# The picks for TensorE's gathers compared from int32 sources in place of float16 ones

**Profile.** The page is one execution under the profiler, slowest core; times in us unless marked ns, Lnnn a source line. Parts: engine busy times, 40 slices in busy tenths (PEclk is TensorE's granted clock), DMA queues, the critical chain, the costliest instruction groups (busy, mean ns, idle before and its releaser), DMA issues.

```text
span 953.4 us, 20755 instructions
## 1 busy us (share of the span) xinstructions
PE 811.9 (85%) x6980; PEld 618.2 (65%) x7089; DVE 577.5 (61%) x2439; ACT 150.7 (16%) x341; POOL 692.1 (73%) x714
## 2 busy tenths in 40 slices
PE   0379899899989999899989889899888889888676
PEld 0246677677667777677767667667666667666455
DVE  5855467477565577377567567467466477445245
ACT  2511111111111111111111111111111111111000
POOL 2487777777777777777777777777777777777771
PEclk9999999999998999999999999999999999999679
DMA  7533333333333343333333332333333333333320
GB/s 227 156 69 81 88 92 83 89 84 87 90 88 83 89 94 83 90 81 92 91 91 82 87 93 78 91 90 82 87 82 90 91 90 82 80 83 82 80 80 22
DMA packets 60632, 85.26 MB, mean 89 GB/s; under 512 B 13265, under 2 KB 48850, under 8 KB 60402
## 3 DMA queue, kind: packets, MB, share of 16 engines
q0 software_dynamic: 33120, 67.87, 27.0%
q1 hardware_dynamic: 15266, 9.99, 3.5%
q10 hardware_dynamic: 12144, 6.03, 2.9%
HBM read 79.85 MB, written 4.00 MB: 88 GB/s over the span
## 4 chain that ended last, share of the span: by engine, by line
PE 39%; POOL 31%; DMA 13%; issue 12%; DVE 3%; ACT 1%; POOLq 0%; SPq 0%; DVEq 0%; ACTq 0%
POOL rows L442 31%; PE p_gather L1027 18%; DMA rows<-h_table,src_T 11%; PE acc L1018 8%; PE p_count L1008 3%; PE p_even L1074 3%; PE p_even L1040 3%; PE p_odd L1074 2%; DMA x_sb<-in_x 1%; DVE part L822 1%; POOL h L424 1%; DMA h_table<-h 0%; DVE picks L661 0%; DVE stats L710 0%; PE acc L1040 0%
## 5 line engine op out<-in xcount | busy, mean ns | idle before, releaser
L442 POOL DMA_INDIRECT rows<-h_table,src_T x690 | 680.0, 985 | 216.5 <-issue 202.8
L1027 PE MATMUL p_gather<-h,picks 128*128 128x384 bf16 x2300 | 487.7, 331 | 0.0
L1018 PE MATMUL acc<-onehot,rows 128*128 128x128 bf16 x2070 | 246.3, 235 | 55.6 <-DMA rows<-h_table,src_T 54.3
L1027 PEld LDWEIGHTS p_gather<-h,picks 128*128 128x128 bf16 x2300 | 207.4, 101 | 69.6 <-issue 2.5
L750 DVE TENSOR_SCALAR picks<-src_h,pick_id 128x512 bf16<-128x512 f16 x575 | 206.3, 364 | 11.5 <-PE p_gather L1027 11.5
L1018 PEld LDWEIGHTS acc<-onehot,rows 128*128 128x128 bf16 x2070 | 147.4, 101 | 99.6 <-issue 78.5
L1008 PE MATMUL p_count<-onehot,one_col 128*128 128x128 bf16 x782 | 174.6, 223 | 34.7 <-ACT counts_T L581 21.0
L742 DVE TENSOR_SCALAR onehot<-iota_w,rel_T 128x128 bf16<-128x128 bf16 x782 | 200.5, 267 | 1.6 <-DVE rel_T L733 0.7
L760 DVE TENSOR_TENSOR sums<-sums,acc 128x128 f32<-128x128 f32 x130 | 37.1, 286 | 166.6 <-ACT sums L565 122.1
L1008 PEld LDWEIGHTS p_count<-onehot,one_col 128*128 128x128 bf16 x782 | 79.6, 102 | 56.5 <-issue 33.2
L565 ACT ACTIVATE sums<-acc 128x384 f32<-128x384 f32 (+1 forms) x131 | 63.1, 482 | 328.8 <-PE acc L1018 319.0
(11 more groups left out here) (115 smaller groups left out, 313.9 us busy)
## 6 DMA issues: line engine op xcount, KB each, us to landing
rows<-h_table,src_T POOLq DMA_INDIRECT x690
src_b<-in_src ACTq DMA_DIRECT2D x23, 256.0 KB, 5.2
nty_row<-in_node_type SPq DMA_DIRECT2D x1, 1562.5 KB
out<-outb SPq DMA_DIRECT2D x24, 64.0 KB
h_table<-h SPq DMA_DIRECT2D x2, 672.0 KB
x_sb<-in_x SPq DMA_DIRECT2D x2, 448.0 KB, 9.8
h_table<-h SPq DMA_DIRECT2D x1, 576.0 KB
w_n<-in_L_gnn_W_node SPq DMA_DIRECT2D x1, 512.0 KB
```

What stands on the lines that cost most here:

```text
L442: return nc.gpsimd.indirect_dma_start(rows[:, slot].rearrange("p k d -> p (k d)"), None, table, bass.IndirectOffsetOnAxis(ap=idx, axis=0))
L1018: last = nc.tensor.matmul(w, lhsT=of[:, k], rhs=hot, start=False, stop=False, skip_group_check=True)
L1027: last = nc.tensor.matmul(p_rows, lhsT=picks[:, g % 2, j, q * P:(q + 1) * P], rhs=h3[:, j].rearrange("p k d -> p (k d)"), start=j == 0, st ...
```

**Starting point.**

- time, median of 3 runs: 952.58 us (948.13 to 958.62)
- profiled execution: its own time, its span: 955.12 us, 953.4 us
- busy: TensorE / VectorE / ScalarE / GpSimd: 811.9 / 577.5 / 150.7 / 692.1 us
- GpSimd's 690 indirect gathers (`rows`, L442): 680.0 us busy, 985 ns mean
- VectorE's 575 picks (L750): 206.3 us busy, 364 ns mean
- VectorE's 782 one-hots (L742): 200.5 us busy, 267 ns mean
- chain that ended last: TensorE 39%, GpSimd 31%, DMA 13%, issue 12%, VectorE 3%, ScalarE 1%

**Computes.**

```python
h = relu(layernorm(x))
hW = einsum('nd,tdf->tnf', h, W_edge) + b_edge[:, None, :]
msg = hW[etypes, src]
seg = dst * 16 + etypes
counts = segment_sum(ones, seg)
agg = segment_sum(msg / counts[seg][:, None], dst)
out = x + relu(h @ W_node[ntypes] + b_node[ntypes] + agg)
```

**Change tried.**

`src_h`, the conversion and its semaphore go; the picks read `src_b` and compare with ids that start at 0 in place of -2048. ScalarE now waits for the picks of the group two before, and loads a group's sources at the same slot as it did. Two buffers that only the branch for unordered edges uses (`onehot_g`, `cnt_row`) become views of `picks`; that branch does not run here.

```diff
-        src_h = sb("src_h", [P, 2, PICK_GROUP * P], F16)
...
-        onehot_g = sb("onehot_g", [P, BW], BF16)
+        onehot_g = picks[:, 0, 0]
...
-        cnt_row = sb("cnt_row", [1, BW], F32)
+        cnt_row = picks[0:1, 0, 1:3].rearrange("p j e -> p (j e)").bitcast(F32)
...
-            nc.gpsimd.iota(pick_id[:], [[P, NJ]], base=-2048, channel_multiplier=1,
+            nc.gpsimd.iota(pick_id[:], [[P, NJ]], base=0, channel_multiplier=1,
...
-            nc.gpsimd.memset(shift[:], -2048.0).then_inc(s_const, 1)
...
-            def sources_to_half(g):
-                act.wait_ge(s_srcb[g % 2], 16 * (g // 2 + 1))
-                if g >= 2:
-                    act.wait_ge(s_pick, NJ * (g - 1))
-                nc.scalar.activation(src_h[:, g % 2], src_b[:, g % 2], ACT.Identity, bias=shift[:, 0:1]).then_inc(s_srch, 1)
-
...
-                    act.wait_ge(s_const, N_CONST)
-                    sources_to_half(0)
             mid(NCHUNK - 1)
-            sources_to_half(1)
...
-                    g, r = divmod(s + 44, PICK_GROUP * PE_EVERY)
+                    g, r = divmod(s + 52, PICK_GROUP * PE_EVERY)
                     if r == 0 and 2 <= g < G_GROUPS:
-                        sources_to_half(g)
-                    if (s + 52) % (PICK_GROUP * PE_EVERY) == 0 and 2 <= (s + 52) // (PICK_GROUP * PE_EVERY) < G_GROUPS:
-                        g = (s + 52) // (PICK_GROUP * PE_EVERY)
-                        act.wait_ge(s_srch, g - 1)
+                        act.wait_ge(s_pick, NJ * (g - 1))
                         load_sources(g)
...
             def pick(g, j):
                 if j == 0:
-                    dve.wait_ge(s_srch, g + 1)
+                    dve.wait_ge(s_srcb[g % 2], 16 * (g // 2 + 1))
                     if g >= 2:
                         dve.wait_ge(s_gath, PICK_GROUP * (g - 1))
-                nc.vector.tensor_scalar(picks[:, g % 2, j], src_h[:, g % 2], pick_id[:, j:j + 1], None,
+                nc.vector.tensor_scalar(picks[:, g % 2, j], src_b[:, g % 2], pick_id[:, j:j + 1], None,
                                         ALU.is_equal).then_inc(s_pick, 1)
```

More of the change, by code:

```diff
@@ L178, in gnn_program @@
         type_id = sb("type_id", [P, 1], F32)
-        shift = sb("shift", [P, 1], F32)
         pace = sb("pace", [P, G], F32)
@@ L281, in gnn_program @@
         s_srcb = [sem(f"s_srcb{k}") for k in range(2)]
-        s_srch = sem("s_srch")
         s_pick = sem("s_pick")
@@ L316, in gnn_program @@
         g_stored = sem("g_stored")
-        N_CONST = 13
+        N_CONST = 12
         N_EDGE_DMAS = 3 * (1 + bool(FULL_ROWS) + bool(OVERLAP))
@@ L614, in _ @@
             with act.Else():
+                act.wait_ge(s_srcb[0], 16)
+                act.wait_ge(s_srcb[1], 16)
                 act.wait_ge(g_segT, 1)
@@ L918, in _ @@
                             dve.nop(nofuse=True)
-                            nc.vector.tensor_scalar(onehot_g[:], iota_g[:].rearrange("p t n -> p (t n)"), seg_T[:, ds(t, 1)],
+                            nc.vector.tensor_scalar(onehot_g, iota_g[:].rearrange("p t n -> p (t n)"), seg_T[:, ds(t, 1)],
                                                     win_neg[:, 0:1], ALU.subtract, ALU.is_equal).then_inc(g_onehot, 1)
@@ L922, in _ @@
                         nc.vector.tensor_copy(sums[:, :, q * SPAN:(q + 1) * SPAN], acc[:, 0]).then_inc(g_copied, 1)
-                        nc.vector.tensor_copy(cnt_row[:], acc[0:1, 1].rearrange("p t n -> p (t n)")).then_inc(g_copied, 1)
+                        nc.vector.tensor_copy(cnt_row, acc[0:1, 1].rearrange("p t n -> p (t n)")).then_inc(g_copied, 1)
                         nc.vector.tensor_scalar(win_neg[:], win_neg[:], float(-BW), None, ALU.add).then_inc(g_copied, 1)
@@ L1154, in _ @@
                             for j in range(3):
-                                nc.tensor.matmul(acc_bank(0), lhsT=rows[:, 0, j], rhs=onehot_g[:], start=False, stop=False)
-                            nc.tensor.matmul(acc_bank(1), lhsT=ones[:], rhs=onehot_g[:], start=False, stop=False).then_inc(g_mm, 1)
+                                nc.tensor.matmul(acc_bank(0), lhsT=rows[:, 0, j], rhs=onehot_g, start=False, stop=False)
+                            nc.tensor.matmul(acc_bank(1), lhsT=ones[:], rhs=onehot_g, start=False, stop=False).then_inc(g_mm, 1)
                         for k in range(2):
```

**After the run.** Change in run time: +4.1%.

The changed kernel takes 990.68 us (median; 989.7 to 995.22) where the kernel before takes 952.58: a ratio of 1.041, 95% interval 1.037 to 1.045. It is 38 us slower. The profiled execution, the slowest of its five, has a span of 993.5 us against 953.4.

The account below looks back on a forecast made before the run. The prediction took GpSimd's gathers to set the pace, held up by VectorE's picks. It summed 952.6 - 0.6 (conversion) + 3.3 (first train) + 8 (other holds) = 963 us, range 948 to 982.

Parts of the forecast that it names:

- GpSimd sets the pace: Loop over tiles: GpSimd's gathers run from 42.8 to 931.7 us, idle almost only for its own issuing, 13.7 us for TensorE.
- The pick's extra time, put at 133 ns: VectorE's 575 picks: reading 512 columns as 32 bits at half the rate adds 133 ns each, 76 us of VectorE.
- The gather beside the first 25 picks, put at 3.3 us more: Start of the loop: the first train of picks grows by 25 x 0.133 = 3.3 us and holds the gather as much longer.
- VectorE's load hidden: In the loop: VectorE, busy 577.5 of 953 us, takes 76 us more without setting the pace, nearly.
- The spread part of the wait, put at 7 to 10 us: Rest of the gathers: picks cause about half of the other 20 us; a third longer hold costs up to twice the wait.
- ScalarE's 0.6 us at the start: Ahead of the last normalisation: dropping the first of 23 conversions may give back about 0.6 us.
- the 13.7 us that might be swallowed: In the loop: GpSimd's 13.7 us of waiting for TensorE may swallow some of the added time.
- The way to the other side: Picks at a quarter rate no longer hold GpSimd; 6.4 and some 10 us return, 938 us; faster by over 1%: 0.13.

**Why the direction was right and the size wrong.**

The cause of the slowdown, shown by the runs: GpSimd issues 690 indirect gathers one behind the other and sets the pace of the loop; a gather that meets VectorE's picks can be held until they end; and a pick that reads 32 bits a column lasts 129 ns longer (493 ns against 364). The gathers are busy 38.4 us longer (718.4 against 680.0 us), and the span grew by 40.1 us.

**GpSimd sets the pace: right.** In six kernels with spans from 936 to 1,015 us, the span less the gathers' busy time is 272.7 to 275.1 us.

**The pick's extra time, put at 133 ns: right.** The trace of the changed kernel has 129 ns in the mean, and 25 picks in a row take 9.97 us in place of 6.64, 133 ns a pick. With the sources converted to float32 by ScalarE as before, and two unused buffers moved as in the change, a pick takes 494 ns and the kernel 987.3 us, so it is the width, not the integer. The Trainium skill ("VectorE: DVE Perf Modes", "The perf-mode tier table") has `tensor_scalar`, the instruction of the pick, at 4x for bf16 and at 2x for fp32 in SBUF, twice the rate for the narrow type; the trace agrees, with 133 ns more for 512 columns that, from the two compares of the trace before, took 133 ns as 16-bit ones (an estimate).

**The gather beside the first 25 picks, put at 3.3 us more: right, in the two profiled executions.** It took 10.80 us in place of 7.35, 3.45 more. It is not in every execution: with float32 sources, and picks of the same length, the gathers there got through at 1.28 us each.

**VectorE's load hidden: right.** With a short memset behind each int32 pick VectorE is busy 659.5 us, more than the changed kernel's 646.2, and the kernel takes 960.4 us, 30 us less than the changed one.

**The spread part of the wait, put at 7 to 10 us: this is the step that failed.** The prediction took picks to cause half of the 20 us that gathers lose beyond the one beside the first 25 picks, and the wait to double at most. Both were too low. In the trace before, all but 0.8 us of that loss lies with gathers that picks overlap. And it grew 2.6-fold: beyond that one gather, those with picks beside them lost 20.0 us and now lose 53.0, which is 33 us in place of some 8.

Where it grew can be read from the trace. Behind the first 25 picks come 25 more, two to a slot of VectorE. There a gather, with the 0.30 us to the next one, lasts two slots in either kernel, four picks; it went from 1.07 to 1.60 us, 0.53 us for picks that are 0.13 us longer. That stretch is short and makes 3 of the 33 us. The other 30 lie in the rest of the loop, with one pick to a slot. There 33 gathers of 1.52 us lose 19 us between them, where the kernel before has two of that length: each would have ended just after a pick began, and ended 0.12 us after the pick did, 0.57 us late with that one pick in the way. Why so many gathers meet the start of a pick in this way when picks are a third longer stays open.

What stands behind a pick matters too. With a short memset behind each pick no gather takes more than 1.35 us, and the same change of width costs 22 us (938.2 to 960.4) in place of 38, so 16 of the 38 us go away with it.

**ScalarE's 0.6 us at the start, and the 13.7 us that might be swallowed: not seen.** The first gather started 0.8 us later in the changed kernel (43.5 against 42.8 us), and in the four other kernels that were run it started between 42.2 and 42.7, with and without the conversion, so a gain of that size is lost in the spread. GpSimd's wait for TensorE stayed, 13.1 us.

**The way to the other side (a pick at a quarter of the rate that holds nothing up, 938 us): did not come.** Its own terms, 6.4 and 10 us off 952.6, make 936. The 32-bit pick ran at half the rate. Written with two tensor sources it took 378 ns more than the float16 pick (742 ns), near the 400 that this way assumed, and held the gathers up still longer: 16.41 us beside the first train, 1,072 ns in the mean, 1,016 us in all.

The Trainium skill ("SBUF — State Buffer", "Who interferes with whom") says that VectorE's fast one-source forms and GpSimd share ports to SBUF, and that whoever comes first has them for the whole instruction. The trace agrees that picks and gathers hold each other up: a gather with no pick beside it takes its 946 to 949 ns in both kernels, one that meets a pick can end 0.12 us after the pick, and with the memset between float16 picks a pick that meets a gather ends 0.12 us after the gather. Beside 25 picks in a row one gather waited for all of them, 10.80 us, so there the measurement goes further than one instruction. The same section says that a VectorE instruction with two inputs in SBUF contends with a GpSimd instruction that reads SBUF, and infers that `tensor_tensor`, a form of two sources, leaves the making of descriptors for a DMA alone, since that needs only to write. The gather here takes its indices (`src_T`) from SBUF, and beside 25 two-source picks it was stalled for 16.41 us: the measurement agrees with the first, and the inference, carried over to this two-source form, does not hold for such a gather.

What stays open, besides: whether it is the memset itself or the wait in front of it that lets a gather in was not tried, and the moved buffers were not run without the wider sources.

**What to carry to other kernels.**

Where GpSimd issues indirect gathers all along and sets the pace, look in the trace at what VectorE runs beside each gather that is longer than the median; the median itself shows nothing. Compares like these then cost by their length and by what follows them at once, even when VectorE has time to spare: narrow sources pay twice, and ScalarE's conversion (0.7 us a group of 25 picks; ScalarE has 1% of the chain) was cheap. A short instruction of another kind behind each can be worth more than it costs: 14 us here with float16 sources, 30 us with int32 ones.

**What the runs showed that was not expected.**

- A memset of 64 two-byte columns behind each pick made the kernel before 1.5% faster, 938.2 us against 952.1. The profile has it as 32 words of 4 bytes, 85 ns, and the distance between undisturbed picks grew from 0.265 to 0.27 us only.
- A gather beside an unbroken train of 25 picks either waits for the end of the train (10.80 us) or gets through at 1.28 us, with picks of the same length. In the second case, with float32 sources, the gather ahead of it was already under way when the train began; so it was with the two-source picks, where the next gather stalled for 16.41 us, so what decides it stays open.
- The kernels with the memset have no such stall in their trace (longest gather 1,275 and 1,352 ns). The float16 one of them also has the narrowest spread of times, 0.4 us against 11 for the kernel before, but the stall does not order the spreads: the kernel with the longest stall spreads over 1.0 us, the int32 kernel with the memset and no stall over 5.2.
